# Projecting the last query tile in chunks among its last heads, subtracting its mean before its deviation is known, and reordering two steps at the start of the heads

## The diff under test

In the last tile, the values of heads 13 to 15 go into another bank (O_END). Heads 0 to 12 are scaled as soon as head 12 is summed; chunks 0 to 2 of four are transposed, copied by VectorE, and projected between the last heads' transposes and values. The fourth chunk follows the last head. The last layer norm's rows have only their mean subtracted before they are transposed; the factor of their deviation goes into the scale of the final sum, and a row's mean comes from the accumulated sum. At the start, the last rounding of values moves behind the drain of head 1, and ScalarE's copy of the high heads' queries moves from slot 0 to slot 1.

```diff
-            if b in ROUND:
+            if b in ROUND[:-1]:
                 round_values(dve, ROUND.index(b))
...
+    AHEAD = HEADS - 3
+    LAST_TILE = NQ - 1
+    PROJECTED, O_END = ps[:, 0, :], ps[:, 1, :]
...
+                    out = O_END if h < 0 and at(it, NQ) else O       # values()
...
+            def turn_chunks():
+                pe.wait_ge(chunks_taken, 1)
+                pe.wait_ge(out_ready, LAST_TILE)
+                for c in range(NC - 1):
+                    last = nc.tensor.transpose(MISC[:, c * P:(c + 1) * P], m.o[:, c * P:(c + 1) * P], m.ident[:])
+                last.then_inc(chunks_turned, 1)
+            def turn_last_chunk():
+                pe.wait_ge(o_taken, LAST_TILE + 1)
+                nc.tensor.transpose(MISC[:, (NC - 1) * P:], m.o[:, (NC - 1) * P:], m.ident[:]).then_inc(o_turned, 1)
+            def project_chunk(c):
+                if c == 0:
+                    pe.wait_ge(chunks_copied, 1)
+                if c == NC - 1:
+                    pe.wait_ge(o_copied, LAST_TILE + 1)
+                product = nc.tensor.matmul(PROJECTED, m.oT[:, c * P:(c + 1) * P], m.w_p[:, c, :], start=(c == 0), stop=(c == NC - 1))
...
             def epilogue():                                      # TensorE
                 turn(NQ, -2)
+                pe.wait_ge(drained, 2 * NQ * HEADS)
                 values(NQ, -3)
+                turn_chunks()
+                project_chunk(0)
                 turn(NQ, -1)
+                project_chunk(1)
                 values(NQ, -2)
+                project_chunk(2)
                 values(NQ, -1)
-                for _, step in projection:
-                    step(NQ - 1)
+                turn_last_chunk()
+                project_chunk(NC - 1)
...
             def norm_last_tile():                                # VectorE
                 dve.wait_ge(x3_ready, f + 1)
+                nc.vector.tensor_scalar(LN_LAST[1], LN_LAST[0], 1.0 / D, None, ALU.mult).then_inc(end_step, 1)
+                dve.wait_ge(end_step, 1)
+                wait(dve, c_turned, f)
+                nc.vector.tensor_scalar(m.cn, m.x3, LN_LAST[1], None, ALU.subtract).then_inc(c_normed, 2)
                 nc.vector.bn_stats(END_STATS, m.x3).then_inc(end_step, 1)
...
                 dve.wait_ge(end_rstd_ready, 1)
-                wait(dve, c_turned, f)
-                nc.vector.tensor_scalar(m.cn, m.x3, END_MOMENTS[:, 0:1], END_RSTD, ALU.subtract, ALU.mult).then_inc(c_normed, 2)
+                nc.vector.tensor_tensor(END_VARIANCE, m.f_scale, END_RSTD, ALU.mult).then_inc(end_step, 1)
+                dve.wait_ge(end_step, 5)
...
                 for s in range(HEADS):                           # VectorE, slots()
                     do(steps, s)
                     drain(it, s)
+                    if first and s == 1:
+                        before.round_values(dve, before.ROUNDED - 1)
...
             def epilogue():                                      # VectorE
+                take_chunks()
                 empty_second(NQ, -2)
+                copy_chunks()
                 empty_second(NQ, -1)
-                for _, step in projection:
-                    step(NQ - 1)
+                take_last_chunk()
+                add_projection(NQ - 1)
                 norm_last_tile()
                 finish(NQ - 1)
...
-                    if s == 0:                                   # ScalarE, slots()
+                    if s == (1 if first else 0):
                         copy_queries_high(it)
...
-                copy_attention(NQ - 1)                           # ScalarE, epilogue()
+                copy_last_chunk()
```

More of the change, by code:

```diff
@@ L1433, in attend @@
     o_copied = sem("attention_copied")
+    part_scaled = sem("last_tile_rows_scaled")
+    chunks_taken = sem("last_tile_chunks_taken")
+    chunks_turned = sem("last_tile_chunks_turned")
+    chunks_copied = sem("last_tile_chunks_copied")
     p_done = sem("projection_done")
@@ L1544, in values @@
                 for j in range(NT):
-                    last = nc.tensor.matmul(O[:, head * HD:(head + 1) * HD], m.pT[:, h % 2, j * P:(j + 1) * P],
+                    out = O_END if h < 0 and at(it, NQ) else O
+                    last = nc.tensor.matmul(out[:, head * HD:(head + 1) * HD], m.pT[:, h % 2, j * P:(j + 1) * P],
                                             m.v_int[j][:, head * HD:(head + 1) * HD], start=(j == 0), stop=(j == NT - 1))
@@ L1595, in begin_projection @@
                     pe.wait_ge(prepared, 2)
+            def turn_chunks():
[13 more added lines that the diff above has]
+                product = nc.tensor.matmul(PROJECTED, m.oT[:, c * P:(c + 1) * P], m.w_p[:, c, :], start=(c == 0), stop=(c == NC - 1))
+                if c == NC - 1:
+                    product.then_inc(p_done, 1)
             def turn_last_in(f):
@@ L1752, in take_attention, with take_chunks, copy_chunks, take_last_chunk @@
                 nc.vector.tensor_tensor(by_head(m.o), by_head(O), over_head(m.row_scale), ALU.mult).then_inc(o_taken, 1)
+            def take_chunks():
+                heads = slice(0, AHEAD)
+                dve.wait_ge(weighed, HEADS * LAST_TILE + AHEAD)
+                nc.vector.reciprocal(m.row_scale[:, HEADS // 2:AHEAD], m.sums[:, HEADS // 2:AHEAD]).then_inc(part_scaled, 1)
+                dve.wait_ge(summed, HEADS * LAST_TILE + AHEAD)
+                dve.wait_ge(low_scaled, LAST_TILE + 1)
+                dve.wait_ge(part_scaled, 1)
+                wait(dve, o_turned, LAST_TILE)
+                nc.vector.tensor_tensor(by_head(m.o)[:, heads], by_head(O)[:, heads],
+                                        m.row_scale[:, heads].unsqueeze(2).to_broadcast([P, AHEAD, HD]), ALU.mult).then_inc(chunks_taken, 1)
+            def copy_chunks():
+                columns = slice(0, (NC - 1) * P)
+                dve.wait_ge(chunks_turned, 1)
+                wait(dve, f_done, LAST_TILE)
+                nc.vector.tensor_copy(m.oT[:, columns], MISC[:, columns]).then_inc(chunks_copied, 1)
+            def take_last_chunk():
+                heads = slice(AHEAD, HEADS)
+                dve.wait_ge(weighed, HEADS * NQ)
+                nc.vector.reciprocal(m.row_scale[:, heads], m.sums[:, heads]).then_inc(part_scaled, 1)
+                dve.wait_ge(summed, HEADS * NQ)
+                dve.wait_ge(part_scaled, 2)
+                nc.vector.tensor_tensor(by_head(m.o)[:, heads], by_head(O_END)[:, heads],
+                                        m.row_scale[:, heads].unsqueeze(2).to_broadcast([P, HEADS - AHEAD, HD]), ALU.mult).then_inc(o_taken, 1)
             def add_projection(e):
@@ L1758, in add_projection @@
                 wait(dve, x3_kept, 2 * e)
-                nc.vector.scalar_tensor_tensor(m.x3, MISC, m.gates[:, 1:2], m.x[:, e, :], ALU.mult, ALU.add,
+                nc.vector.scalar_tensor_tensor(m.x3, PROJECTED if at(e, LAST_TILE) else MISC, m.gates[:, 1:2], m.x[:, e, :], ALU.mult, ALU.add,
                                                accum_out=LN_LAST[0]).then_inc(x3_ready, 1)
@@ L1764, in finish @@
                 dve.wait_ge(x3_kept, 2 * f + 2)
-                nc.vector.scalar_tensor_tensor(m.x[:, f, :], MISC, m.f_scale, m.x[:, f, :], ALU.mult, ALU.add).then_inc(out_ready, 1)
+                nc.vector.scalar_tensor_tensor(m.x[:, f, :], MISC, END_VARIANCE if at(f, LAST_TILE) else m.f_scale, m.x[:, f, :], ALU.mult, ALU.add).then_inc(out_ready, 1)
             queries = ((9, greatest_query), (9.25, scale_query), (9.5, invert_scale), (15.5, next_scale))
@@ L1774, in norm_last_tile @@
                 dve.wait_ge(x3_ready, f + 1)
+                nc.vector.tensor_scalar(LN_LAST[1], LN_LAST[0], 1.0 / D, None, ALU.mult).then_inc(end_step, 1)
+                dve.wait_ge(end_step, 1)
+                wait(dve, c_turned, f)
+                nc.vector.tensor_scalar(m.cn, m.x3, LN_LAST[1], None, ALU.subtract).then_inc(c_normed, 2)
                 nc.vector.bn_stats(END_STATS, m.x3).then_inc(end_step, 1)
-                dve.wait_ge(end_step, 1)
+                dve.wait_ge(end_step, 2)
                 nc.vector.bn_aggr(END_MOMENTS, END_STATS).then_inc(end_step, 1)
-                dve.wait_ge(end_step, 2)
+                dve.wait_ge(end_step, 3)
                 nc.vector.tensor_scalar(END_VARIANCE, END_MOMENTS[:, 1:2], LN_EPS, None, ALU.add).then_inc(end_step, 1)
@@ L1913, in epilogue @@
             def epilogue():
-                pool.wait_ge(end_step, 3)
+                pool.wait_ge(end_step, 4)
                 nc.gpsimd.tensor_tensor(END_RSTD, END_VARIANCE, m.minus_half[:, 0:1], ALU.pow).then_inc(end_rstd_ready, 1)
@@ L1964, in copy_attention, with copy_last_chunk @@
                 nc.scalar.copy(m.oT, MISC).then_inc(o_copied, 1)
+            def copy_last_chunk():
+                act.wait_ge(o_turned, LAST_TILE + 1)
+                nc.scalar.copy(m.oT[:, (NC - 1) * P:], MISC[:, (NC - 1) * P:]).then_inc(o_copied, 1)
             def copy_last_in(f):
```

## What the kernel has to compute

```python
x = x + tanh(g_xattn[0]) * conv_mixer(layernorm(x), ...)        # long convolution
x = x + tanh(g_ffn[0])   * routed_experts(layernorm(x), ...)
# quantised attention, 16 heads of 32, over all 2048 context tokens
q = fq_sym(layernorm(x) @ Wq + bq);  k = fq_sym(...);  v = fq_sym(...)
a = fq_unsigned(softmax(q @ k.T))                               # rows of 2048
x = x + tanh(g_xattn[1]) * ((a @ v) @ Wp + bp)
# last layer
x = x + tanh(g_ffn[1]) * (layernorm(x) @ ternary(W).T + bias)
```

## Where the time went without the edit

| | us |
|---|---|
| median of 3 runs | 641.94 (641.52 to 643.64) |
| the profiled execution's own time | 642.36 |
| its span, slowest core (cores: 634.2 to 640.6) | 640.6 |
| busy in that span | PE 562.8, DVE 543.9, ACT 268.9, POOL 259.6 |

### Profiler output for the unedited kernel

One profiled execution on the slowest core, in us unless ns is written; L12 is line 12 of the kernel. 1 busy time (PEld: TensorE's weight loads), 2 busy tenths in 40 slices (PEclk: granted clock), 3 DMA queues, 4 the chain that ended last, 5 costly groups with the idle time before them and its releaser, 6 DMA issues. The chain is left out here.

```text
span 640.6 us, 8550 instructions; the slowest of 8 cores (634.2 to 640.6 us)
## 1 busy us (share of the span) xinstructions
PE 562.8 (88%) x3238; PEld 379.8 (59%) x3238; DVE 543.9 (85%) x808; ACT 268.9 (42%) x295; POOL 259.6 (41%) x168
## 2 busy tenths in 40 slices
PE   1586599999999999997999988999999799879975
PEld 1353488888888888884567533444444355556642
DVE  2498899999999999997986289999797998999932
ACT  2384232232232322312433111144556498999940
POOL 0168686665766766712111000066568602002100
PEclk9899699999999999997999899998999589999977
DMA  7736365868776857643004200000000200000000
GB/s 206 236 99 137 131 74 92 102 104 89 106 94 95 102 91 100 103 53 82 1 2 100 81 1 1 1 1 1 0 2 2 65 2 2 2 2 1 3 17 16
DMA packets 23906, 38.37 MB, mean 60 GB/s; under 512 B 3541, under 2 KB 8149, under 8 KB 23866
## 3 DMA queue, kind: packets, MB, share of 16 engines
q1 hardware_dynamic: 23866, 37.83, 32.8%
HBM read 37.14 MB, written 0.69 MB: 59 GB/s over the span
## 5 line engine op out<-in xcount | busy, mean ns | idle before, releaser
L515 POOL TENSOR_TENSOR sb_region_c<-sb_region_a,sb_region_b 128x2048 f32<-128x2048 f32 x31 | 116.4, 3754 | 54.2 <-DVE sb_kv_low L613 53.4
L597 PE MATMUL psum<-sb_kv_high,sb_windows_high 128*128 128x512 f32 x320 | 125.7, 393 | 9.0 <-DVE sb_kv_low L613 9.0
L904 PE MATMUL psum<-sb_region_d,sb_region_b 128*128 128x512 f32 x256 | 126.6, 620 | 3.3 <-DVE sb_work L1211 3.3
L551 ACT CAST sb_kv_high<-sb_region_c 128x2048 fp32r<-128x2048 f32 (+1 forms) x35 | 61.5, 1761 | 159.6 <-PE psum L597 147.6
L597 PE MATMUL psum<-sb_kv_low,sb_windows_high 128*128 128x512 f32 x320 | 125.4, 392 | 0.0
L597 PE MATMUL psum<-sb_kv_high,sb_windows_low 128*128 128x512 f32 x320 | 125.4, 392 | 0.0
L1676 DVE TENSOR_SCALAR_CACHE_REDUCE sb_work<-psum,sb_small 128x1024 f32<-128x1024 f32 x64 | 79.6, 1274 | 1.0 <-ACT sb_region_b L1932 0.6
L613 DVE TENSOR_TENSOR sb_kv_low<-sb_region_c,sb_kv_high 128x1792 fp32r<-128x1792 f32 (+1 forms) x34 | 76.9, 2262 | 2.0 <-ACT sb_kv_high L551 1.9
L597 PEld LDWEIGHTS psum<-sb_kv_high,sb_windows_high 128*128 128x128 f32 x320 | 60.7, 190 | 23.1 <-issue 10.2
L649 DVE TENSOR_TENSOR sb_region_c<-psum,sb_turned_ctx 128x2048 f32<-128x2048 f32 x31 | 71.1, 2292 | 2.9
L654 DVE TENSOR_REDUCE sb_region_a<-sb_region_c 128x256 f32<-128x2048 f32 x31 | 70.5, 2273 | 0.0
(11 more groups left out here) (227 smaller groups left out, 837.1 us busy)
## 6 DMA issues: line engine op xcount, KB each, us to landing
sb_windows_high<-k_parts SPq DMA_DIRECT2D x32, 256.0 KB, 5.0
sb_windows_low<-k_parts SPq DMA_DIRECT2D x32, 256.0 KB, 6.2
sb_x<-x SPq DMA_DIRECT2D x4, 1024.0 KB, 13.1
sb_region_c<-ctx SPq DMA_DIRECT2D x16, 256.0 KB, 5.8
sb_turned_ctx<-ctx_turned SPq DMA_DIRECT2D x32, 128.0 KB, 3.3
sb_region_d<-L_xattn_Wkv SPq DMA_DIRECT2D x1, 2048.0 KB, 9.4
sb_keys<-L_ffn_weight SPq DMA_DIRECT2D x1, 1024.0 KB, 6.6
sb_x<-L_ffn_expert_w SPq DMA_DIRECT2D x1, 1024.0 KB
```

The costliest lines, as they stand in the source:

```text
L515: return engine.tensor_tensor(four(m.kv[:, g % 2, :])[:, cbs], v[:, cbs, g, :].unsqueeze(2).to_broadcast(shape), c[:, cbs, g, :].unsqueeze ...
L551: nc.scalar.copy(m.kv_high[:, u, lo * WIDE:hi * WIDE], m.kv[:, u, lo * WIDE:hi * WIDE]).then_inc(kv_high, 1)
L597: last = nc.tensor.matmul(m.psum[:, NC * u + lc, :], weights, rows[:, u, chunk], start=(mc == 0 and n == 0), stop=(mc == lc and n == len(p ...
L904: last = nc.tensor.matmul(out[:, u, :], cT[:, c, t, :], m.w_kv[:, c, column:column + D], start=(c == 0), stop=(c == NC - 1 and n < NT))
```

## Expected

A serial tail after the last head's values was taken to bound the kernel. Terms: 641.94 - 5 (chunks, between 3 and 5.7) - 2 (mean) + 0.4 (start) = 635.3 us; predicted 635.4 us, within 633.4 to 638.0.

## On the chip

Change in run time: -1.1%.

The changed kernel took 636.40 us (median; 635.62 to 637.77) beside 642.79 us (641.52 to 643.91) for the kernel before, measured together: a ratio of 0.9894, with a 95% interval of 0.9874 to 0.9915, so 1.06% faster. By the ratio that is 6.8 us (5.5 to 8.1); by the two medians 6.4 us.

What follows compares the result with a forecast made beforehand.

Steps and rivals of the forecast that it cites:

- Three chunks hidden among the last heads keep TensorE at its full clock: Last heads of the last tile: three chunks leave TensorE less idle, holding its clock; some 5.7 us removed, about 3 at lower clock.
- The last values end 1.2 us later, and the last chunk is through near 620.6 us: Behind the last head: values end near 618.7 instead of 617.5, one 0.86 us chunk ends near 620.6 instead of 626.3.
- Subtracting the mean alone saves 2 us ahead of the last product: Last layer norm: with the deviation moved to the output, about 1.6 us remain of 3.56, 2 us less.
- The last product may move by 1 us either way: Last layer's product: no change of its own, but its clock could move it by 1 us either way.
- The start loses 0.4 us: Start: the 0.64 us wait for the first exponential goes, about 1 us waiting for the last keys appears; 0.4 us lost.
- The shifted start might hold the lower clock for ten more heads: Start, strongest way to slower: ten heads at 0.85 us each, 8.5 us, ending at 643.8 us; chance of slower 0.03.
- its two large terms: In the tail: projection by chunks, 5 us (between 3 and 5.7), and the earlier mean subtraction, 2 us.
- the term of the chunks: Last heads and projection: 5 us saved, between 3 and 5.7.

## Looking back

### Why the prediction was right, and where its sum was off

It forecast 635.4 us, 6.5 us less than the 641.94 us of before; measured were 636.4 us, 6.4 us less than the 642.79 us beside it. The main cause of the faster time is the projection by chunks. On the median core of one trace it brings the last tile's residual sum 5.86 us nearer to the sum of the first tile (16.45 to 10.59 us), and put alone into the kernel before it made that 4.2 us faster (2.7 to 5.7).

*Three chunks hidden among the last heads keep TensorE at its full clock.* Right, and this carried more than the hiding. On the slowest core of the kernel before, TensorE's granted clock was 1.00 up to about 615 us. TensorE waited 1.94 us, until 614.5 us, for the last head's transposes to be let in, and from 615.2 to 620.1 us the clock was 0.50, which is 1.2 GHz. The projection behind it took 6.25 us. With idle matmuls put into the waits of the kernel before, and the projection left where it was, the clock stayed at 1.00, the projection took 3.70 us on all eight cores, and the kernel was 3.1 us faster (1.9 to 4.2): 3.48 us of the 5.86 were there, since the last head's transposes, the attention's and the projection ran at 2.4 GHz. The other 2.38 us are the work that the chunks take out of the line behind the last head. The Trainium skill, "TensorE: Matmul & The Clock Gate", section "Why this matters for your kernels", advises avoiding long idle gaps between bursts of matmuls, since the clock falls after one. The runs agree on the advice (0.72 before against 1.00 after over 611 to 620 us), but the gap of 1.94 us is shorter than those that the page warns of, and the clock fell all the same.

*The last values end 1.2 us later, and the last chunk is through near 620.6 us.* The trace has them at 618.69 and 620.85 us. Set against the start of the first tile's final sum, which came 0.36 us later in that trace, the values were 0.8 us later. The last chunk took 1.13 us, not 0.86: that price was its step in a dense row of matmuls, and here it stands alone. In all, the term came out at 5.86 us, just above its range of 3 to 5.7, and the 5 taken in the sum was 0.9 too small.

*Subtracting the mean alone saves 2 us ahead of the last product.* Right: 3.56 us became 1.53, and alone it made the kernel 2.2 us faster (1.0 to 3.4). The deviation's way through GpSimd is still there, but it runs beside the last product and ends 5.4 us or more ahead of the product's end. What the term is worth depends on its company. From the first tile's final sum to the last one's start the median core took 27.58 us before, 23.90 with this term alone, 21.83 with the chunks alone and 20.27 with both. So it saved 3.7 us alone, where the shorter wait let four cores run the last product at full clock, and 1.6 us beside the chunks, where the product began at the lower clock on all eight.

*The last product may move by 1 us either way.* It moved by about half a microsecond the wrong way: from the normalised rows to the final sum 8.14 us in place of 7.60. In the kernel before, TensorE had come up to the full clock about two thirds into this product, which took 5.53 us on the slowest core; after, it did so only in the last microsecond or so, and the product took 6.29 us. With the earlier mean alone, four cores ran the same product at full clock in 3.70 us. So an estimated 2 to 3 us of the tail still hang on that clock (6.29 against 3.70).

*The start loses 0.4 us.* This step had a wrong price. The waits were as forecast (0.64 us gone, 0.90 and 0.25 us new), but the last rounding of values was carried over at 1.72 us, its price beside a GpSimd operation on another tensor; in its new place, with GpSimd idle, it took 0.96 us. On these rows the four changes make 0.25 us gained. The runs cannot settle so small a term: the two moves alone gave a ratio of 1.0005 (0.9988 to 1.0021), which holds the 0.4 us lost as well.

*The shifted start might hold the lower clock for ten more heads.* It did not: after, the clock was 1.00 from 514.5 us on or earlier on all eight cores, where the kernel before reached it between 507.6 and 516.0 us.

The terms as measured, -5.86 - 2.03 + 0.54, make 7.35 us on the median core, against 6.6 us in the forecast's sum and 6.8 us (5.5 to 8.1) by the ratio. The chunks, the mean and the start, each tried alone, moved the time by -4.2, -2.2 and +0.3 us, together -6.1. The difference between these sums is within their intervals. The forecast's mechanism held in its two large terms. That its total came within 0.2 us of the ratio's 6.8 is in part luck: the term of the chunks was 0.9 us too small and that of the start 0.4 too dear, the last product was set at no cost and lost 0.5, and the 0.7 us that is left over does not show above the noise of the total.

### What to carry to other kernels

A serial tail costs twice: by its length, and because the engine that waits in it may do its own part at half its clock. Before moving work to fill a wait, fill the wait with idle work: that measures what the clock alone is worth (here 3.5 of 5.9 us), and what is left is the worth of the hiding. A part tried alone is not worth what it is worth beside another that changes the same engine's clock (the mean: 3.7 us of the tail alone, 1.6 beside the chunks). When a move shortens the line ahead of a later burst, look at the clock that this burst then meets, and price a moved instruction by a row without its old neighbours.

### What the runs showed of the hardware

- The same eight matmuls of 128x512 took 3.70 us at a granted clock of 1.00, and 6.25 to 6.76 us where nearly all of them met the lower clock. Cores of one execution differ: in the kernel before, the projection took 6.25 to 6.76 us on six cores, 5.09 on one and 3.70 on another, and the last product took 6.77 us on the core whose projection had been quick.
- On the slowest core before, the clock fell from 1.00 to 0.50 at about 615 us; the longest wait of TensorE between the last heads ahead of that was 1.94 us. With idle matmuls in the waits the clock stayed at 1.00 through the projection on all eight cores.
- Two roundings of 128x512 on VectorE took 1.72 us while GpSimd scaled another tensor, and 0.96 us while GpSimd was idle. The place is not the reason: on one core of the kernel with the chunks alone GpSimd began only after the rounding, which took 0.95 us in its old place, and GpSimd's four scalings then took 6.20 us where they took 6.86 beside the rounding. The Trainium skill, "SBUF — State Buffer", section "Who interferes with whom", says that VectorE and GpSimd share a pair of ports and can contend for it; these rows agree that the two slow each other, and that the ports are the cause no run here shows.
